# The last LayerNorms of a mixture-of-experts layer: square roots on ScalarE, by batch, and two batches normalised in fused VectorE passes

### What is the reference?

```python
def _layernorm(x, axis=-1, eps=1e-05):
    m = jnp.mean(x, axis=axis, keepdims=True)
    v = jnp.var(x, axis=axis, keepdims=True)
    return (x - m) / jnp.sqrt(v + eps)
...
logits = (x @ gate_w + gate_b) / TEMP          # the two largest of 8 are kept
gate_probs = jax.nn.softmax(masked, axis=-1)
h = jax.nn.gelu(jnp.einsum('bsd,edf->bsef', x, w1) + b1, approximate=False)
expert_out = jnp.einsum('bsef,efd->bsed', h, w2) + b2
out = jnp.einsum('bse,bsed->bsd', gate_probs, expert_out)
out = (out - mu) / jnp.sqrt(var + EPS) * ln_g + ln_b
...
x = _layernorm(x + _L0_attn_ref(x, L0_attn_W_Q, L0_attn_W_K, L0_attn_W_V), axis=-1)
x = _layernorm(x + _L0_ffn_ref(x, ...), axis=-1)
```

### What does the change do?

Square roots are taken by ScalarE for batches 4 to 7, in seven calls (`ROOTS` gives their tiles), behind one call that loads its table after the last gelu; VectorE follows with a reciprocal. Batches 0 to 3 keep the chain of ten. The first LayerNorm of batches 4 and 7 is made by VectorE alone, in `(x - mean) * ln_g` and `* rstd + residual`, four 128x128 tiles each. The set of batches 4 to 6 and that of 7 are gone: the engines work by batch, in the order of `last_steps()`, and batches 4, 5, 7 and 6 are stored with a transfer each. Batches 0 to 3 get their last scaling on ScalarE in one go. The diff leaves out the lines that only drop the set number from names and arguments.

```diff
-        SETS = [(0, 4 * TB), (4 * TB, 7 * TB), (7 * TB, 8 * TB)]
+        EARLY = 4 * TB
...
-        ORDER = ((0, 0), (0, 1), (1, 0), (1, 1), (2, 0), (2, 1))
-
-        def units(n, tail):
-            return (4 if tail else 3) * (SETS[n][1] - SETS[n][0]) // TB + 3
+
+
+        ROOTS = ((4, 6), (6, 7), (4, 5), (5, 6), (7, 8), (7, 8), (6, 7))
+
+        def root_tiles(r):
+            return slice(ROOTS[r][0] * TB, ROOTS[r][1] * TB)
...
-            for n, (t0, t1) in enumerate(SETS):
-                sp.wait_ge(res_ready[n], (t1 - t0) // 2)
-                sp.dma_start(out_p[:, t0:t1, :], pair[:, 1, t0:t1, :]).then_inc(stored, 16)
-            sp.wait_ge(stored, 16 * len(SETS))
+            sp.wait_ge(res_ready, EARLY // 2)
+            sp.dma_start(out_p[:, 0:EARLY, :], pair[:, 1, 0:EARLY, :]).then_inc(stored, 16)
+            for b, parts in ((4, 1), (5, 1), (7, 1), (6, 2)):
+                sp.wait_ge(late_ready[b], parts)
+                sp.dma_start(out_p[:, b * TB:(b + 1) * TB, :], pair[:, 1, b * TB:(b + 1) * TB, :]).then_inc(stored, 16)
+            sp.wait_ge(stored, 16 * 5)
...
+            def scale_and_shift(k):
+                return nc.scalar.activation(pair[:, 1, k, :], pair[:, 0, k, :], ACT.Identity,
+                                            bias=sum_shift[:, k:k + 1], scale=sum_rstd[:, k:k + 1])
+
+            def normalise(second, first, end):
+
+                act.wait_ge(moments_ready, second + 1)
+                for t in range(first, end, 2):
+                    scale_and_shift(t)
+                    scale_and_shift(t + 1).then_inc(res_ready if second else normed, 1)
+
+            def take_root(r):
+
+                act.wait_ge(aggregated, r + 1)
+                tiles = root_tiles(r)
+                nc.scalar.activation(sum_var[:, tiles].rearrange("p (t a) -> p t a", a=1), sum_moments[:, tiles, 1:2],
+                                     ACT.Sqrt, bias=eps[:]).then_inc(rooted, 1)
+
+            def normalise_late(b, r, done, n=TB):
+
+                act.wait_ge(scaled, r + 1)
+                for k in range(b * TB, b * TB + n):
+                    m = scale_and_shift(k)
+                m.then_inc(done, 1)
...
-            normalise(0, 1, 2 * (J - 69), 12)
-            normalise(1, 0, 0, 12)
-            normalise(0, 1, 12, 16)
-            normalise(2, 0, 0, TB)
-            normalise(1, 1, 0, 12)
-            normalise(2, 1, 0, LAST_ACT)
+            nc.scalar.activation(unused[:], ones[:, 0:1], ACT.Sqrt)
+            normalise(1, 2 * (J - 69), EARLY)
+            take_root(0)
+            take_root(1)
+            normalise_late(5, 0, late_normed[5])
+            normalise_late(6, 1, late_normed[6])
+            take_root(2)
+            normalise_late(4, 2, late_ready[4])
+            take_root(3)
+            take_root(4)
+            normalise_late(5, 3, late_ready[5])
+            take_root(5)
+            normalise_late(7, 5, late_ready[7])
+            take_root(6)
+            normalise_late(6, 6, late_ready[6], LAST_ACT)
...
+            vec.memset(eps[:], EPS)
...
+            def minus_mean_times_rstd(tiles):
+                return vec.scalar_tensor_tensor(out=sum_shift[:, tiles].rearrange(one, a=1), in0=sum_moments[:, tiles, 0:1],
+                                                scalar=-1.0, in1=sum_rstd[:, tiles].rearrange(one, a=1),
+                                                op0=ALU.mult, op1=ALU.mult)
...
+            def add_pair(b):
+                tiles = slice(b * TB, (b + 1) * TB)
+                dve.wait_ge(pair_loaded[b], 16 * TOPK)
+                vec.tensor_tensor(pair[:, 0, tiles, :], pair[:, 0, tiles, :], pair[:, 1, tiles, :], ALU.add)
+
+            def take_stats(b):
+                for t in range(b * TB, (b + 1) * TB):
+                    vec.bn_stats(sum_stats[:, t, :], pair[:, 0, t, :])
+
+            def aggregate(b):
+                for t in range(b * TB, (b + 1) * TB):
+                    m = vec.bn_aggr(sum_moments[:, t, :], sum_stats[:, t, :])
+                return m
+
+            def times_g(b):
+                z_ = pair[:, 1, b * TB:(b + 1) * TB, :]
+                vec.tensor_tensor(z_, z_, over(lng, TB), ALU.mult)
+
+            def plus_x(b):
+                tiles = slice(b * TB, (b + 1) * TB)
+                vec.tensor_tensor(pair[:, 0, tiles, :], pair[:, 1, tiles, :], rows[:, 0, tiles, 0:D], ALU.add)
...
+                for q, (what, b) in enumerate(((add_pair, 4), (take_stats, 4), (aggregate, 4), (add_pair, 5), (take_stats, 5))):
+                    if first <= done + q < end:
+                        dve.drain()
+                        what(b)
...
+            def finish_root(r, shifted=True):
+
+                tiles = root_tiles(r)
+                dve.wait_ge(rooted, r + 1)
+                m = vec.reciprocal(sum_rstd[:, tiles], sum_var[:, tiles])
+                if shifted:
+                    dve.drain()
+                    m = minus_mean_times_rstd(tiles)
+                m.then_inc(scaled, 1)
+
+            def centre_times_g(b):
+                for t in range(b * TB, (b + 1) * TB):
+                    vec.scalar_tensor_tensor(out=pair[:, 1, t, :], in0=pair[:, 0, t, :], scalar=sum_moments[:, t, 0:1],
+                                             in1=lng[:], op0=ALU.subtract, op1=ALU.mult)
+
+            def times_rstd_plus_x(b):
+                for t in range(b * TB, (b + 1) * TB):
+                    vec.scalar_tensor_tensor(out=pair[:, 0, t, :], in0=pair[:, 1, t, :], scalar=sum_rstd[:, t:t + 1],
+                                             in1=rows[:, 0, t, 0:D], op0=ALU.mult, op1=ALU.add)
+
+            def second_stats(b):
+                dve.drain()
+                take_stats(b)
+                dve.drain()
+                aggregate(b).then_inc(aggregated, 1)
+
+            def scale_first(b):
+                dve.wait_ge(late_normed[b], 1)
+                times_g(b)
+                dve.drain()
+                plus_x(b)
+
+            def last_steps():
+                dve.drain()
+                aggregate(5).then_inc(aggregated, 1)
+                add_pair(6)
+                dve.drain()
+                take_stats(6)
+                finish_root(0)
+                dve.drain()
+                aggregate(6).then_inc(aggregated, 1)
+                centre_times_g(4)
+                finish_root(1)
+                dve.drain()
+                times_rstd_plus_x(4)
+                second_stats(4)
+                scale_first(5)
+                finish_root(2)
+                second_stats(5)
+                add_pair(7)
+                dve.drain()
+                take_stats(7)
+                finish_root(3)
+                dve.drain()
+                aggregate(7).then_inc(aggregated, 1)
+                dve.drain()
+                centre_times_g(7)
+                finish_root(4, shifted=False)
+                dve.drain()
+                times_rstd_plus_x(7)
+                second_stats(7)
+                scale_first(6)
+                finish_root(5)
+                second_stats(6)
+                finish_root(6)
+                dve.drain()
+                for t in range(6 * TB + LAST_ACT, 7 * TB):
                     m = vec.tensor_scalar(pair[:, 1, t, :], pair[:, 0, t, :], sum_rstd[:, t:t + 1], sum_shift[:, t:t + 1],
                                           ALU.mult, ALU.add)
-                m.then_inc(res_ready[-1], (t1 - t0 - LAST_ACT) // 2)
+                m.then_inc(late_ready[6], 1)
...
-            final_units(HEAD_UNITS + (J - TAIL_AT) * UNITS_A_TILE, sum(units(n, tail) for n, tail in ORDER))
-            last_outputs()
+            last_steps()
```

More of the change, by code:

```diff
@@ L77, in moe_block @@
         ones = sb("ones", [P, NP * E])
+        eps = sb("eps", [P, 1])
         unused = sb("unused", [P, 1])
@@ L219, in moe_block @@
         pair_loaded = [sem(f"pair_loaded{b}") for b in range(B)]
-        moments_ready = [sem(f"moments_ready{n}") for n in range(len(SETS))]
-        normed = [sem(f"normed{n}") for n in range(len(SETS))]
-        res_ready = [sem(f"res_ready{n}") for n in range(len(SETS))]
+        moments_ready, normed, res_ready = sem("moments_ready"), sem("normed"), sem("res_ready")
+        aggregated, rooted, scaled = sem("aggregated"), sem("rooted"), sem("scaled")
+        late_normed = {b: sem(f"late_normed{b}") for b in (5, 6)}
+        late_ready = {b: sem(f"late_ready{b}") for b in (4, 5, 6, 7)}
         stored = sem("stored")
@@ L240, in moe_block, with units @@
         HEAD_AT, TAIL_AT, UNITS_A_TILE = 49, 59, 2
-        NORM_AT = ((0, 0, 57), (0, 1, 69))
+        NORM_AT = ((0, 57), (1, 69))
         LAST_ACT = TB // 2
-        ORDER = ((0, 0), (0, 1), (1, 0), (1, 1), (2, 0), (2, 1))
-        def units(n, tail):
-            return (4 if tail else 3) * (SETS[n][1] - SETS[n][0]) // TB + 3
+        ROOTS = ((4, 6), (6, 7), (4, 5), (5, 6), (7, 8), (7, 8), (6, 7))
+        def root_tiles(r):
+            return slice(ROOTS[r][0] * TB, ROOTS[r][1] * TB)
```

(66 more changed lines are left out.)

### Where does the old version spend its time?

The page is one execution under the profiler, slowest core; times in us unless marked ns, Lnnn a source line. Parts: engine busy times, 40 slices in busy tenths (PEclk is TensorE's granted clock), DMA queues, the critical chain, the costliest instruction groups (busy, mean ns, idle before and its releaser), DMA issues.

```text
span 311.4 us, 7575 instructions
## 1 busy us (share of the span) xinstructions
PE 244.9 (79%) x1867; PEld 221.8 (71%) x1868; DVE 175.7 (56%) x961; ACT 179.7 (58%) x536; POOL 174.3 (56%) x296
## 2 busy tenths in 40 slices
PE   2898989988994863999997999999999999930000
PEld 2567866866873853998895999999999999920000
DVE  0146685865686652353842233366369589786763
ACT  3276764763764466484755655555555788658054
POOL 8100066588588788768887656566655655570000
PEclk9999999996999659699997999999999999985555
DMA  5797121221214324122235776768698756312404
GB/s 138 222 336 221 36 61 43 61 79 43 69 45 111 103 62 130 54 63 74 55 100 133 243 236 188 221 163 232 185 337 278 210 181 237 104 44 76 136 0 135
DMA packets 44770, 42.38 MB, mean 136 GB/s; under 512 B 5408, under 2 KB 33488, under 8 KB 44736
## 3 DMA queue, kind: packets, MB, share of 16 engines
q1 hardware_dynamic: 40416, 33.10, 37.7%
q0 software_dynamic: 4320, 8.92, 8.3%
HBM read 27.89 MB, written 12.01 MB: 128 GB/s over the span
## 4 chain that ended last, share of the span: by engine, by line
PE 61%; DVE 16%; issue 8%; ACT 7%; DVEq 3%; another core or an unknown queue 2%; DMA 1%; SPq 0%; ACTq 0%
PE bank L535 18%; PE bank L546 18%; PE bank L427 5%; PE bank L400 4%; PE bank L386 3%; DVE sum_stats L1048 3%; PE bank L467 2%; DVEq L1034 2%; ACT probs L618 2%; PE bank L448 2%; PE bank L415 2%; PE bank L391 2%; DVE pair L1040 2%; ACT rows L610 2%
## 5 line engine op out<-in xcount | busy, mean ns | idle before, releaser
L681 ACT ACTIVATE h<-bank,b_cols 128x128 f32<-128x128 f32 x284 | 81.1, 377 | 57.5 <-PE bank L535 40.1
L1172 POOL DMA_INDIRECT returned<-x,slot_back x71 | 71.0, 1000 | 48.5 <-DVE x L1010 29.3
L546 PE MATMUL bank<-w_all,h 128*128 x568 | 81.5, 286 | 2.6 <-issue 2.5
L535 PE MATMUL bank<-slot_xT,w_now 128*128 128x128 f32 x568 | 79.1, 283 | 0.6 <-issue 0.6
L546 PEld LDWEIGHTS bank<-w_all,h 128*128 128x128 f32 x568 | 71.3, 196 | 4.8 <-issue 3.8
L535 PEld LDWEIGHTS bank<-slot_xT,w_now 128*128 128x128 f32 x568 | 72.7, 199 | 1.2 <-issue 1.1
L1165 POOL DMA_INDIRECT slots<-rows,slot_of x64 | 61.9, 966 | 17.8 <-issue 15.5
L1158 POOL MEMSET pause_out<- 1x200 f32 x131 | 33.3, 254 | 38.9 <-DVE rows L879 38.8
L785 DVE CAST slot_back<-slot_x 128x1 uint32<-128x1 f32 x71 | 10.5, 148 | 64.7 <-PE bank L535 44.5
L691 ACT ACTIVATE pair<-pair,sum_shift,sum_rstd 128x128 f32<-128x128 f32 x62 | 25.6, 498 | 18.4 <-DVE sum_shift L1023 18.4
L427 PEld LDWEIGHTS bank<-v,probsT 128*128 128x128 f32 x160 | 22.3, 214 | 8.5 <-issue 6.5
(11 more groups left out here) (153 smaller groups left out, 327.1 us busy)
## 6 DMA issues: line engine op xcount, KB each, us to landing
w_now<-in_L_ffn_w_dram SPq DMA_DIRECT2D x47, 256.0 KB
slot_x<-slots SPq DMA_DIRECT2D x71, 65.0 KB
w_all<-in_L_ffn_w_dram SPq DMA_DIRECT2D x16, 256.0 KB, 5.7
pair<-returned SPq DMA_DIRECT2D x16, 256.0 KB, 2.8
x<-n_L_attn_embeddings_dram SPq DMA_DIRECT2D x8, 256.0 KB, 4.4
rows<-rows SPq DMA_DIRECT2D x8, 256.0 KB, 3.4
returned<-x,slot_back POOLq DMA_INDIRECT x71
slots<-rows,slot_of POOLq DMA_INDIRECT x64
```

The costliest lines, as they stand in the source:

```text
L535: m = nc.tensor.matmul(o, w1_now[:, s, cols], slot_xT[:, s % RING, :], start=True, stop=True)
L546: m = nc.tensor.matmul(o, h[:, s % RING, c * P:(c + 1) * P], w2_c, start=False, stop=(c == FC - 1))
L681: m = nc.scalar.activation(h[:, s % RING, cols], bank_[:, cols], ACT.Gelu, bias=b1_cols[:, c:][:, bass.ds(first, 1)])
L1172: g_.indirect_dma_start(returned, bass.IndirectOffsetOnAxis(ap=slot_back[:, j:j + 1], axis=0), y[:, j % Y_RING, :], None).then_inc(y_retur ...
```

### How fast was the old version?

| | us |
|---|---|
| median of 3 runs | 312.5 |
| the profiled execution, time | 313.2 |
| the profiled execution, span of the trace | 311.4 |
| VectorE's waits for ScalarE's tiles behind the last gelu | 1.71 and 1.72 |
| end of ScalarE's last gelu | 272.54 |
| a ScalarE operation of 128x4 (egap), mean | 0.204 |
| VectorE RECIPROCAL 128x4, mean | 0.175 |

### What was expected?

VectorE was taken to set the pace behind the last gelu: 14.1 us removed, about 5.3 given back, net 8.8, and 0.5 at the end. 312.5 - 8.8 - 0.5 gives about 303.2; stated 303.5 us, range 301.5 to 306.0.

### Did it help?

The kernel now needs 2.9% less time.

The changed kernel takes 303.65 us (median of 10 runs, 301.66 to 306.29) against 312.18 us (10 runs): ratio 0.9707, 95% interval 0.9674 to 0.9741, so about 9.1 us less of 312.2 (8.5 by the two medians). A ratio is one of mean times, without the profiled execution and without slow runs (over 1.5% above the fastest, at a lower granted clock); the one trace that is of a slow run, with batches 4 and 7 scaled by ScalarE, is read only where TensorE does not run. The profiled execution took 302.2 us, its span is 300.5 us against 311.4.

The account below looks back on a forecast made before the run.

Parts of the forecast that it names:

- the inverse roots off VectorE: Behind the last gelu: four inverse roots leave VectorE's path, the last 2.5 us, in all 10.7 us saved.
- The two waits of 1.7 us for ScalarE's tiles: VectorE's waits for ScalarE's first four tiles, 1.71 and 1.72 us, vanish, as those are scaled during another batch's work.
- What VectorE gets back: Behind the last gelu: added work, waits and crossings on VectorE, about 5.3 us, leaving net 8.8 us saved.
- the 14.1 us removed: On VectorE behind the last gelu: 10.7 us of inverse roots and the waits of 1.71 and 1.72 us go.
- The first root: On ScalarE behind table load and twelve tiles: there at about 278.9 from 272.5 us; VectorE waits 0.6 us.
- eight 128x128 passes in place of two 128x512 ones: Two batches on VectorE: four small passes take 0.9 us against 0.77, so 0.5 us added in all.
- The seven reciprocals: Added on VectorE behind ScalarE's roots: six with a shift, about 0.45 us each, 3.0 us.
- The last root's wait: The last root queues on ScalarE behind four tiles of batch 7: another 0.6 us for VectorE.
- The end: Last 256 KB store, landing 3.4 us after issue behind 768 KB before, now goes alone: 0.5 us less.
- The rival of reloaded tables: ScalarE reloads at each Identity/Sqrt alternation, some ten loads of 1.28 us, time about 315; slower by over 1%: 0.03.

### Why was the prediction right?

**Main cause: the inverse roots off VectorE.** The prediction said that behind the last gelu VectorE's queue sets the end, and that most of what can be saved there is its four chains of ten small operations, 10.7 us, which make 1/sqrt(var + eps). That is what happened. With ScalarE's roots alone (its tiles in two halves, so that the last root does not queue behind them, but sets, passes and store transfers as before), the stretch from VectorE's aggregate of batch 5 to the end fell from 35.25 to 27.0 us; the whole change brings it to 25.7. So the roots are 8.2 of the 9.6 us that the stretch became shorter. With the old chain put back into the changed kernel, VectorE's part of that stretch (up to its last output) rose from 22.8 to 35.4 us and the kernel was 1.1% slower than the one before. A chain costs 2.4 us for four values a row, since each of its steps takes 0.24 us whatever little it computes; root, reciprocal and shift take 0.87 us including both crossings.

**The two waits of 1.7 us for ScalarE's tiles: said to vanish, and they did.** These were VectorE's waits for the first four tiles that ScalarE scales. Their worth was mostly spent again: the order that removes them needs seven roots instead of four, has a wait of 1.60 us in a new place, and the fused passes cost more than the ones that they replace. Against the roots alone the rest of the change is worth 27.0 - 25.7 = 1.3 us. Within that order the fused passes pay: with ScalarE scaling batches 4 and 7 instead, VectorE's part was 1.85 us longer in the one trace taken, while the times of the whole kernel (ratio 0.9715 against 0.9707) do not resolve it.

**What VectorE gets back, the new work and waits that are set against the 14.1 us removed (10.7 of chains, 3.4 of waits): forecast 5.3 us, measured 14.1 - 8.4 = 5.7. The sum held because its terms missed in both directions, so its closeness is in part luck.**
- The first root was said to be there 6.4 us after the last gelu, with a wait of 0.6 us. It came after 7.1 us (278.32 - 271.23), and VectorE waited 1.60. The step that failed was the count of tiles ahead of it: twelve were counted, fourteen stand there, since the last pass of the expert loop adds two of 0.39 us behind the last gelu. VectorE also arrived a little earlier. With the root moved ahead of most of them the wait vanished and the stretch was 1.7 us shorter.
- For each of two batches, eight 128x128 passes in place of two 128x512 ones were said to cost 0.5 us for both batches together. A batch's eight take 1.02 + 1.21 = 2.23 us against 1.54 for the two large ones, 1.4 us for both batches. The Trainium skill, page "VectorE: DVE Perf Modes", section "The TRN2 errata", says that an operation from SBUF pays a fixed extra cost per instruction, so that many small tiles pay it each and one large tile once; the trace agrees: 1.14 us for four fused passes of 128 against 0.69 for one pass of 512.
- The seven reciprocals, six of them with a shift, were sized at 3.0 us and took 3.3. The last root's wait was sized at 0.6 us and was 0.48. In the new trace VectorE also stands still for 0.43 us without a wait that the trace shows; before, such a pause of 0.61 us lay inside the second chain and is part of the 10.7.
- These terms (3.3, 1.4, 2.1 of waits, 0.4) make 7.2 us, and 5.7 were measured. What makes up for it the prediction did not see: the new program leaves out some of the waits for the pipe (`dve.drain()`) between VectorE's steps. With such a wait, the instruction behind a batch's four aggregates started 0.49 us after them (288.26 to 288.75, 0.46 in the kernel before); without one it starts after 0.30 (282.86 to 283.16). The trace has five such places, and three more where a reciprocal follows a pass or statistics at once (two others are in the times of the fused passes already): by an estimate of 0.16 us each, 1.3 of the 1.5 us. No run put these waits back alone.

**The end: 0.5 us forecast, 1.2 measured.** The prediction said that the last store, no longer behind one of 768 KB, saves 0.5 us. From ScalarE's last tile to the end it took 3.8 us before and 2.6 now. Only 0.7 us of this comes back when the stores of batches 4 and 5 are held until batch 7 is done. With the roots alone the end was as short (2.6 us) with 768 KB in one transfer, since the tiles of that transfer were ready 2.6 us before the last tile and not 1.7; so a store close ahead of the last one is what costs. The other 0.5 us has a likely source: in the trace of before the stores ran at 290 GB/s, in all later ones at about 347, and by an estimate from these rates the last 1 MB takes 3.6 us against 3.0. It is not how the stores are cut, since the kernel with the roots alone has the same three transfers and ran them at 347 GB/s, its first, of 1 MB, landing in 4.5 us against 5.1. Why the trace of before is slower there stays open.

**The rival of reloaded tables did not come about.** The rival said that ScalarE loads a table anew at each change between square root and scaling, which would have made the kernel slower. The trace has one load of 1.28 us between the last gelu and the roots, and none between the seven roots and the scaling. The Trainium skill, page "ScalarE: Activation LUTs", section "Table sets: the hidden batching unit", says that cheap functions such as identity are in every set; the trace agrees: of the 54 scaling operations 20 run ahead of this load, among gelus, and 34 behind it, among square roots.

### What carries over to other kernels?

Look for chains of operations on a few values on the engine that sets the pace: they cost by the step, not by the value, and one function call on an idle engine with a reciprocal behind it can replace ten of them, even with the trip there and back. When the order is then cut finer to hide waits, count how many such chains or trips the finer order adds, and what stands ahead of the first one in the other engine's queue: including work left over from the last pass of a loop. Leaving out waits for the pipe between steps that do not depend on each other is worth looking at too, at 0.16 us each here. An engine that was idle a moment before a change can be the one that is waited for after it: ScalarE was, for 1.60 us.

### What was not expected of the hardware?

- The stretch behind the last gelu repeats closely, whatever the level of the run: VectorE's part was 22.81 and 22.82 us in two kernels that differ only in their stores, while the whole kernel of before took 311.3, 312.2 and 320.3 us beside different runs. A change of half a per cent is read from such a stretch, not from the medians: holding the stores gave a lower ratio (0.9681) than the changed kernel had, and was 0.7 us longer where it acted.
- A table switch cost ScalarE only the load: 1.28 us, and the next operation began 0.01 us later.
